# One more split key tile per head, two high parts moved to ScalarE, and a new order on GpSimd

### What is the reference?

```python
# x: (1, 2048, 128); 16 heads of 8 channels
def attn(x):                       # on layernorm(x)
    Q, K, V = (split_heads(x @ W.T + b) for W, b in ((Wq, bq), (Wk, bk), (Wv, bv)))
    scores = einsum('bhqd,bhkd->bhqk', Q, K) / sqrt(8)
    scores = conv over the keys, 3 taps, that mixes all 16 heads, + conv_b
    out = einsum('bhqk,bhkd->bqhd', softmax(scores), V)
    return out @ Wo.T + bo
def ffn(x):                        # on layernorm(x)
    pi = sinkhorn(-(x @ gate_W.T), 20 iterations);  top 2 of 8 experts per token
    return sum over the two of pi * (silu(x @ W_gate.T) * (x @ W_up.T)) @ W_down.T
x = x + layernorm(attn(layernorm(x)))
x = x + layernorm(ffn(layernorm(x)))
```

### What does the change do?

Key tile 14 joins the split tiles of heads 1 to 14, so that there are eight in place of seven. ScalarE makes the high part of key tiles 4 and 10 in the function `high_probs`, which was there but had no tiles; it runs after the first exponential of the next key tile, and GpSimd then waits for it and makes the low part alone. GpSimd's order in a head becomes: `kc_lo`, splits 0 and 2, values, tap 0, result, tap 1, splits 4 and 6, tap 2, split 8, `kc_hi`, split 10, `pair_dif`, splits 12 and 14.

```diff
-SPLIT, SPLIT_FIRST, HI_BY_ACT = (0, 2, 4, 6, 8, 10, 12), (6, 8, 12), ()
+SPLIT, SPLIT_FIRST, HI_BY_ACT = (0, 2, 4, 6, 8, 10, 12, 14), (6, 8, 12), (4, 10)
 ...
                 low, new = h + 1 < H, h + 2 < H
                 if low:
                     low_keys(h + 1)
+                split(h, 0)
+                split(h, 2)
+                if low:
                     next_values(h + 1)
-                split(h, 0)
                 if new:
                     tap_product(h + 2, 0)
                 if h:
 ...
                 if new:
                     tap_product(h + 2, 1)
                     start_sum()
-                split(h, 2)
                 split(h, 4)
+                split(h, 6)
                 if new:
                     sum_landed(h + 2, 1)
                     tap_product(h + 2, 2)
                     start_sum()
-                split(h, 6)
                 split(h, 8)
```

### Where does the old version spend its time?

One profiled execution on the slowest core, in us unless ns is written; L12 is line 12 of the kernel. 1 busy time (PEld: TensorE's weight loads), 2 busy tenths in 40 slices (PEclk: granted clock), 3 DMA queues, 4 the chain that ended last, 5 costly groups with the idle time before them and its releaser, 6 DMA issues. The chain is left out here.

```text
span 1481.1 us, 23556 instructions
## 1 busy us (share of the span) xinstructions
PE 1412.3 (95%) x8781; PEld 662.1 (45%) x8781; DVE 1193.6 (81%) x2192; ACT 1046.6 (71%) x1202; POOL 1038.8 (70%) x542
## 2 busy tenths in 40 slices
PE   6899999999999999999999999999999399899997
PEld 3433444444444444444444444444444266465664
DVE  5788888888888888888888888888877768756464
ACT  5777777777777877777777778777767354556564
POOL 2955979788897979797888979797700034555554
PEclk9999999999999999999999999999999789999999
DMA  1030322222130303222222303032021000000000
GB/s 41 1 72 18 77 43 44 43 44 51 43 72 15 72 16 78 40 47 43 44 55 39 72 15 72 15 78 72 15 65 57 1 1 1 1 9 7 0 7 8
DMA packets 29218, 55.34 MB, mean 37 GB/s; under 512 B 12984, under 2 KB 13760, under 8 KB 25536
## 3 DMA queue, kind: packets, MB, share of 16 engines
q0 software_dynamic: 4032, 29.36, 9.6%
q1 hardware_dynamic: 25088, 24.68, 7.1%
HBM read 23.50 MB, written 1.17 MB: 17 GB/s over the span
## 5 line engine op out<-in xcount | busy, mean ns | idle before, releaser
L777 DVE TENSOR_TENSOR probs<-score_pv_ps,shift 128x512 f32<-128x512 f32 x1024 | 664.9, 686 | 150.9 <-PE score_pv_ps L624 150.8
L732 ACT ACTIVATE probs<-probs,cb_all 128x1024 f32<-128x1024 f32 x512 | 587.8, 1148 | 177.2 <-DVE probs L777 173.9
L622 PE MATMUL score_pv_ps<-q_hi,kc_hi 128*128 128x512 f16 x1024 | 389.5, 380 | 1.7 <-DVE probs L777 0.9
L623 PE MATMUL score_pv_ps<-q_lo,kc_hi 128*128 128x512 f16 x1024 | 388.1, 379 | 0.0
L624 PE MATMUL score_pv_ps<-q_hi,kc_lo 128*128 128x512 f16 x1024 | 388.1, 379 | 0.0
L695 ACT ACTIVATE dif_abs<-max_ps 128x1024 f32<-128x1024 f32 x248 | 252.0, 1016 | 83.2 <-PE max_ps L580 80.4
L760 DVE CUSTOM_DVE_ANT_0 dif_abs<-max_ps,dif_abs 128x1024 f32<-128x1024 f32 x248 | 301.1, 1214 | 0.2 <-ACT dif_abs L695 0.2
L897 POOL TENSOR_TENSOR a_lo<-a,a_hi 128x512 f16<-128x512 f32 x128 | 148.1, 1163 | 124.8 <-ACT a_hi L960 117.8
L516 POOL TENSOR_TENSOR wdT_lo<-probs,wdT_hi 128x2048 f16<-128x2048 f32 x51 | 209.1, 4100 | 4.3
L516 POOL TENSOR_TENSOR wuT_lo<-probs,wuT_hi 128x2048 f16<-128x2048 f32 x50 | 205.1, 4101 | 4.2
L622 PEld LDWEIGHTS score_pv_ps<-q_hi,kc_hi 128*128 128x128 f16 x1024 | 99.6, 97 | 175.1 <-issue 45.8
(11 more groups left out here) (205 smaller groups left out, 1683.6 us busy)
## 6 DMA issues: line engine op xcount, KB each, us to landing
kc_scratch<-kc_scratch POOLq DMA_DIRECT2D x28, 1024.0 KB, 7.4
shift<-shift_rows SPq DMA_DIRECT2D x60, 256.0 KB, 3.8
kc_scratch<-L_ffn_W_down SPq DMA_DIRECT2D x2, 1024.0 KB, 5.3
x<-L_attn_query SPq DMA_DIRECT2D x4, 256.0 KB, 3.8
out<-x SPq DMA_DIRECT2D x4, 256.0 KB, 2.4
shift_rows<-negmax SPq DMA_DIRECT2D x60, 2.0 KB, 1.4
taps_all<-L_attn_conv_w SPq DMA_DIRECT2D x8, 3.0 KB, 2.2
w_raw<-L_attn_Wq SPq DMA_DIRECT2D x1, 64.0 KB
```

Of the source, the lines that this page charges most:

```text
L622: nc.tensor.matmul(dst, kc_hi[:, h % 3, ks], q_hi[:, qs], start=True, stop=False)
L623: nc.tensor.matmul(dst, kc_hi[:, h % 3, ks], q_lo[:, qs], start=False, stop=False)
L732: nc.scalar.activation(two, two, ACT.Exp, bias=cb_all[:, 0, h:h + 1], scale=1.0 / SQD).then_inc(exp_done, 1)
L777: nc.vector.tensor_tensor(probs[:, (h * NT + kt) % PRING, c, :], score_bank(h, s), shift[:, par, c, :], ALU.add).then_inc(sub_done, 1)
```

### How long did it take before?

| what | value |
|---|---|
| median of 3 runs (lowest to highest) | 1483.08 us (1482.76 to 1484.8) |
| profiled execution: time, span | 1482.9 us, 1481.1 us |
| TensorE matmul, whole span | 1412.3 us (95%) |
| VectorE, ScalarE, GpSimd, whole span | 1193.6, 1046.6, 1038.8 us |
| from 570 to 640 us (70 us): TensorE, VectorE, ScalarE, GpSimd | 70.00, 61.26, 54.26, 61.06 us busy |
| starts of two `kc_lo` on GpSimd, one head apart | 606.23 and 674.18 us |
| granted TensorE clock from 570 to 640 us | 1.00 |

### Faster or slower?

The kernel needs nearly the same time, 0.33% less.

| | before | after |
|---|---|---|
| median, 6 runs each (lowest to highest) | 1482.92 us (1480.94 to 1484.8) | 1477.68 us (1476.39 to 1479.18) |
| ratio, 95% interval | | 0.9967 [0.9955, 0.998] |
| profiled execution: time, span | 1482.9, 1481.1 us | 1476.93, 1475.1 us |
| first score products of two heads in a row, mid-attention | 67.95 us apart | 67.52 us apart |
| from 570 to 640 us: ScalarE, GpSimd busy (of 70 us) | 54.26, 61.06 us | 57.71, 63.85 us |

A forecast was written before the change was run, and what follows sets the result against it. TensorE, without idle time in mid-attention, was taken to bound the kernel. From 1482.92 us, 6.2 us saved less some waiting (0.9 us by the reflection) gave 1477.8 us, range 1475.8 to 1483.4.

The forecast's parts named there:

- TensorE bounds a head, and tile 14 saves it 0.45 us in 14 heads, 6.2 us: Mid-attention, TensorE never idles; splitting key tile 14 cuts its 0.88 us to 0.43 in heads 1 to 14, 6.2 us less.
- GpSimd and ScalarE have the room: Per head, GpSimd gets 2.2 us more against 5.2 us idle before kc_lo; ScalarE, busy 54 of 70 us, gains two copies.
- ScalarE's copy of 2048 columns takes 1.9 to 2.2 us: Each of ScalarE's two added copies per head takes 1.9 to 2.2 us, estimated from its 1.15 us for 1024 columns.
- The chain from ScalarE's copy of tile 10 over GpSimd's low part to pair_dif: Mid-head, the copy starts at about 657.3 and pair_dif ends at 665.7 to 666.1 us; TensorE wants it at 666.14.
- the rival that the forecast named: Chain to pair_dif 1 us longer, TensorE waits 0.9 us in 14 heads: 1489.5 us; slower by over 0.2% had chance 0.12.
- Tile 14's low part ends about 4 us into the next head, half a microsecond before its product: GpSimd finishes tile 14's low part about 4 us into the next head, about half a microsecond before TensorE's product.
- Some tenths of waiting in some of the heads: In attention, later deliveries make TensorE wait some tenths of a us per head in some heads, reducing the 6.2 us.

### Why the prediction came out as it did

**The main cause of the gain is that TensorE, which has no idle time in the middle of attention, does tile 14's product with V in two fp16 parts in place of one fp32 product.** With that split alone added to the kernel before, the time was 1477.64 us, against 1477.68 us for the full change; with the rest of the change and without the split it was 1483.23 us, against 1482.82 us for the kernel before (median of the 25 runs taken beside these).

- *TensorE bounds a head, and tile 14 saves it 0.45 us in 14 heads, 6.2 us.* Right in kind, a little large (and 14 x 0.45 is 6.3). The head went from 67.95 to 67.52 us, 0.43 us. The 0.88 us of a whole tile was read where one stands alone; tile 14 stood behind another whole one, and the two took 1.74 us together (609.53 to 611.27), so the second cost 0.86 us. A whole tile thus takes about four times the 0.215 us of one fp16 part. The Trainium skill's page "FP8 and Floating Point Precision", section "TensorE Precision Notes", puts true fp32 at four passes through the array. This trace agrees, with 0.86 to 0.88 us for the whole tile. And the gain came in full in 13 heads only, as the fourteenth product falls into the last head, which lost 0.39 us by waiting.
- *GpSimd and ScalarE have the room.* Right: over one head GpSimd is busy 61.37 us in place of 59.32, 2.05 us more where the forecast had 2.2, and it no longer waits for TensorE before kc_lo, the low part of the next head's keys. It had more room than the forecast needed. With all eight splits on GpSimd it was busy 67.65 of 70 us and TensorE waited for its low parts in no head but the last, so ScalarE's help bought no time.
- *ScalarE's copy of 2048 columns takes 1.9 to 2.2 us.* It took 1.90 us.
- *The chain from ScalarE's copy of tile 10 over GpSimd's low part to pair_dif, which TensorE needs for the row maxima, just fits.* Right: the forecast had pair_dif ending up to 0.4 us ahead of TensorE, and it ended 0.35 us ahead (660.72 to 661.07). That this is a deadline, and not only two rows near each other, was shown by moving the copy one exponential later: TensorE waited 1.35 us in each of 13 heads, and the kernel took 1499.27 us. So the rival that the forecast named, a chain 1 us longer that would cost more than the split gains, is real here, though in 13 heads and not in the 14 that the forecast counted. It did not come to pass, as each piece of the chain took its forecast length. (The row that the forecast reads for the copy's start adds up to 657.40 us, 656.25 + 1.15, and not 657.3; in the changed kernel the copy starts 1.05 us after that exponential's start, which is 657.3 again.)
- *Tile 14's low part ends about 4 us into the next head, half a microsecond before its product.* It ended 4.08 us in and 0.35 us before the product.
- *Some tenths of waiting in some of the heads.* This step failed. TensorE waited for GpSimd in none of heads 1 to 14; both margins are 0.35 to 0.37 us in each of heads 1 to 13. The only new wait, 0.64 us by its row and 0.82 us from start to start, came in the last head: it works out no row maxima of a next head, so TensorE is there 0.86 us sooner, and tile 14's low part, which hangs on the exponentials, is 0.25 us later.

The forecast time of 1477.8 us stands for 6.2 us saved and 0.9 us of waiting. The traces show 14 x 0.43 = 6.0 us saved and 0.8 us of waiting, which leaves 5.2. That the two sizes of waiting agree is luck: the forecast spread it over heads that had none, and did not look at the last head. It is in part luck, too, that the medians differ by nearly these 5.2 us, as the runs of one kernel spread over 2.8 to 5.3 us.

It follows, too, that two of the three parts of this change are idle weight in this kernel. ScalarE's high part for tile 10 even takes margin away. With GpSimd making it, pair_dif was ready 1.59 us before TensorE asked. With ScalarE making it and GpSimd's order unchanged it was 0.34 us, and in the full change 0.35 us, since ScalarE starts it only after the next tile's first exponential and GpSimd stands idle until it comes, 3.94 us in the full change.

### What carries over to other kernels?

When one engine has no idle time, price a change by what it takes off that engine's rows from start to start, then list each delivery that the others now make later and put its end beside the row that uses it; a small margin can be enough if it repeats, as the one of 0.35 to 0.37 us did here in 13 heads. Work moved to a less busy engine can arrive later than where it was, because it takes its turn in that engine's order: here it put 3.94 us of idleness into the engine that it was to relieve. A change of several parts should be run part by part, as the one part may hold all of the gain.

### What did the runs show of the hardware that was not expected?

The same kernel's times spread by about as much as the change is worth: tile 14's split alone ran from 1476.45 to 1481.55 us, while in its profiled execution the third to fourteenth heads take 67.52 or 67.53 us each. Much of it is made ahead of attention, as one pair of executions shows. With the split alone the profiled execution took 1476.45 us, and attention's first score product started at 52.89 us; with ScalarE's two high parts added, and GpSimd's old order kept, it took 1481.69 us at the same 67.52 us a head, and that product started at 57.76 us.

A part of it is in the products that make the keys, in fp32. They took these times (one line's instructions, with minimum, median and longest duration in ns), in the profiled execution of the kernel before:

```profile
L336 PE MATMUL bank<-hT,wT x8: 592/951/1194, 15.7 to 20.8; 128*128 128x512 f32 x8
```

The same line in the profiled execution after:

```profile
L336 PE MATMUL bank<-hT,wT x8: 592/592/667, 15.7 to 18.8; 128*128 128x512 f32 x8
```

Nothing of these products differs between the two kernels. The longest is twice the shortest, as the two levels of TensorE's clock (1.2 and 2.4 GHz) are to each other. TensorE had been idle for 1.2 us just before, in both. The profile gives the granted clock of this stretch as 1.00 in both, but that rests on no record: the first record of the clock lies at 31.10 us in the trace before and at 25.32 us in the one after. So the durations speak for the lower level in the one execution, nothing recorded speaks against it, and no run settled it. The Trainium skill's page "TensorE: Matmul & The Clock Gate", section "Seeing it yourself", warns that trace events of the clock are not always reliable. That there is no record of a stretch, as here, is another thing, and no run here shows a record that is wrong.

The next products on TensorE started at 21.26 us before and at 19.20 us after, and the first score product of attention at 55.22 and 53.16 us: 2.06 us that have nothing to do with the change. In the profiled pair the expert part went the other way (322.2 and 323.5 us to the end of the span), so the spans differ by 5.97 us: 2.06 + 5.18 - 1.27. For a change of a third of a per cent the heads' periods are the better measure than any single time.
